# One batch of a selective scan in two token halves with a carried state, and an issue table for every batch

### Which function is being tuned?

```python
    def _L0_attn_ref(hidden_states, W_in, conv_w, conv_b, W_x, W_dt, dt_bias, A, D, W_out):
...
        def step(h, inp):
            dt_t, u_t, B_t, C_t = inp
            dA = jnp.exp(dt_t[..., None] * A)
            h = dA * h + (dt_t * u_t)[..., None] * B_t[:, None, :]
            return (h, jnp.einsum('bdn,bn->bd', h, C_t))
        _, ys = jax.lax.scan(step, h0, xs)
        y = ys.transpose(1, 2, 0) + D[:, None] * u
        y = y * jax.nn.silu(z)
        y = fwht(y.transpose(0, 2, 1))
        return jnp.einsum('ble,de->bld', y, W_out)
...
        def expert_step(acc, p):
            A1, B1, A3, B3, A2, B2, we = p
            h1 = base1 + xf @ A1.T @ B1.T * LORA_SCALE
            h3 = base3 + xf @ A3.T @ B3.T * LORA_SCALE
            act = jax.nn.silu(h1) * h3
            out = act @ w2.T + act @ A2.T @ B2.T * LORA_SCALE
            return (acc + we[:, None] * out, None)
...
    x = x + _L0_attn_ref(_layernorm(x, axis=-1), ...)
    x = x + _L0_xattn_ref(ctx_512, ctx_512, mask_SxS2_bk1, mask_BxS2_bf0, _layernorm(x, axis=-1), ...)
    x = x + _L0_ffn_ref(_layernorm(x, axis=-1), ...)
    return x
```

### What does the change do?

The scans are now listed as five units: batches 0 to 2 whole, 32 steps each, and batch 3 as two units of 16 steps, tokens 0 to 127 and 128 to 255. A step of a half takes four states of 128 tokens, so it has the same 512 columns. The state at token 127, times the decay of token 128, is kept (`carry_out`, GpSimd, one small operation per step of the first half) and added to the first input of each block of the second half (one more small GpSimd operation per step there); the decays of those tokens are made by four more ScalarE operations (`first_decays`), and a step of a half has four decay operations of 127 columns instead of two of 255. Every piece of a rest belongs to a unit and covers that unit's tokens: the rest of batch 3 is issued twice, on 128 tokens each, with 128-column matmuls. The beat is now an eighth of a step instead of half of one, and each front and each rest has a whole table of its own, so the order on every engine is new for all batches. The tables also put the norm, the first projections and the first part of the convolution of batch 1 into the front of batch 0, and the split of `w_x` and the Hadamard fold of `w_out` to its start. In the tables below, an age of 256 of a rest is the end of its unit's scan steps, and 8 is one step.

```diff
-SLOT = 2 * STEPS
-
-DECAY, INPUT, LOAD_B, TURN, WEIGH = -2, -3, -14, 11, 13
-LEAD = SLOT + 8
-TAIL = 194
-FIRST, LAST = -LEAD, BATCH * SLOT + TAIL
+SEGMENTS = ((0, 0, TT), (1, 0, TT), (2, 0, TT), (3, 0, 1), (3, 1, 1))
+STARTS = tuple(sum(s[2] for s in SEGMENTS[:i]) * STEPS // TT for i in range(len(SEGMENTS) + 1))
+UNITS = len(SEGMENTS)
+STEP_ALL = STARTS[-1]
+
+DECAY, INPUT, LOAD_B, CARRY, TURN, WEIGH = -8, -12, -56, 12, 44, 52
+PACE = 8
+LEAD = PACE * 3 * STEPS
+EARLY = PACE * STEPS
+TAIL = PACE * 160
+FIRST, LAST = -PACE * (STEPS + 4), PACE * STEP_ALL + TAIL
 
 
 AT = {
...
+AT_F0 = {
+    "pe.f_proj_x": (480, 481), "pe.f_turn": (480,), "pe.f_conv": (482, 482), "pe.f_proj_z": (480, 483),
+    "pe.f_xproj": (483, 483), "pe.f_cproj": (483,), "pe.f_dtproj": (483, 483), "act.f_norm": (480,),
...
+AT_R2 = {
+    "dve.ffn_gate": (448, 464, 468, 484, 492, 500, 500, 508, 516, 517, 524, 533), "dve.g_weights": (508,),
+    "dve.p_mask": (541,), "dve.e_out": (557,), "pool.n_rstd": (356,), "pe.a_scores": (340,), "act.a_qk": (192,),
...
+AT_R3 = {
...
+    "pe.ffn_lora": (425, 426, 426, 427, 428, 429, 429, 429, 430, 431, 432, 433), "pe.ffn_ranks": (434, 435, 436),
+    "dve.o_skip": (376, 388), "dve.o_x1": (396,), "dve.a_stats": (396,), "dve.a_gate": (404,), "dve.a_mask": (412,),
+    "dve.a_x2": (412,), "dve.n_stats": (412,), "dve.g_hot": (428,), "dve.g_top": (428,), "dve.g_select": (429,),
+    "dve.ffn_gate": (429, 430, 431, 432, 433, 434, 434, 434, 434, 435, 436, 437), "dve.g_weights": (428,),
...
+AT_R4 = {
...
+    "pe.ffn_lora": (309, 310, 310, 310, 311, 312, 312, 312, 313, 314, 314, 314), "pe.ffn_ranks": (314, 314, 315),
+    "dve.ffn_gate": (310, 310, 310, 310, 310, 310, 310, 310, 310, 310, 310, 310), "dve.g_weights": (308,),
...
+AT_F1 = {
+    "sp.x_load": (684,), "sp.b_store": (672,), "pe.f_turn": (226,), "pe.f_proj_x": (227, 227),
+    "pe.f_conv": (227, 580), "pe.f_proj_z": (564, 676), "pe.f_xproj": (652, 668), "pe.f_cproj": (684,),
...
+    "act.f_exp": (704, 720), "act.f_softplus": (736,), "pool.f_rstd": (225,), "dve.f_stats": (225,),
+    "dve.f_clip": (228, 528), "dve.f_conv": (568, 608), "dve.f_silu": (644, 644), "dve.f_uclip": (644, 644),
...
+        def states(k):
+
+            u, b, a0, na, g = segment(k)
+            blocks = 2 * TT // na
+            return b, blocks, blocks * g, slice(a0 * P, (a0 + na) * P)
...
+        def carries(k):
+
+            u, b, a0, na, g = segment(k)
+            return a0 + na < TT
...
+        def unit(u):
+
+            b, a0, na = SEGMENTS[u]
+            return b, range(a0, a0 + na), slice(a0 * P, (a0 + na) * P), slice(a0, a0 + na)
...
-            def ffn_base(b, f):
-
-                pe.wait_ge(s["n_xft"], b + 1)
-                bank, n = ffn_ps[f % 2], 2 * FT * b + 4 * (f // 2) + f % 2 + 1
+            def ffn_base(u, f):
+
+                b, tiles, cols, part = unit(u)
+                pe.wait_ge(s["n_xft"], u + 1)
+                bank, n = ffn_ps[f % 2], 2 * FT * u + 4 * (f // 2) + f % 2 + 1
                 take(bank, ("h_copy", n), ("h_gate", n))
                 for o, w in enumerate((w1, w3)):
                     for k in range(DK):
-                        mm(pair(bank, o), w[:, k, f * P:f * P + P], xf_t[:, k, :],
+                        mm(pair(bank, o)[:, cols], w[:, k, f * P:f * P + P], xf_t[:, k, cols],
                            start=(k == 0 and o == 0), stop=False, skip_group_check=True)
 
-            def ffn_lora(b, j):
-
...
+            def first_decays(k):
+
+                u, b, a0, na, g = segment(k)
+                act.wait_ge(s["f_dt"], 2 * b + 2)
+                for c in range(CT):
+                    last = go(first_decay[:, c, :], a_log[:, c, :], ACT.Exp,
+                              scale=dt[b % 2][:, c, (a0 + na) * P:(a0 + na) * P + 1])
+                last.then_inc(s["first_ready"], 1)
+
             def decays(k):
-                b, n, c = k // STEPS, (k // 4) % NP, k % 4
+
+                b, blocks, n, cols = states(k)
+                c = k % 4
                 act.wait_ge(s["f_dt"], 2 * b + c // 2 + 1)
                 act.wait_ge(s["pads_set"], 1)
                 if k >= 2:
                     act.wait_ge(s["scanned"], k - 1)
-                for j in range(2):
-
-                    last = go(pair(decay[k % 2], j)[:, 1:T], dt[b % 2][:, c, 1:T], ACT.Exp,
-                              scale=a_log[:, c, 2 * n + j:2 * n + j + 1])
+                bank = blocks_of(decay[k % 2][:, :], blocks)
+                if k >= 2 and states(k - 2)[1] < blocks:
+                    go(bank[:, 1::2, 0], magic[:, 0:2], ACT.Copy, scale=0.0)
+                for j in range(blocks):
+
+                    last = go(bank[:, j, 1:], dt[b % 2][:, c, cols][:, 1:], ACT.Exp, scale=a_log[:, c, n + j:n + j + 1])
                 last.then_inc(s["decay_ready"], 1)
 
-
...
-                b, g, c = k // STEPS, k // 4, k % 4
+
+                b, blocks, n, cols = states(k)
+                g, c = k // 4, k % 4
+                into = blocks_of(bu[:, k % 3, :], blocks)
                 pool.wait_ge(s[f"b_landed{g % BRING}"], 16 * (g // BRING + 1))
                 pool.wait_ge(s["f_dtu"], 2 * b + c // 2 + 1)
                 if k >= 3:
                     pool.wait_ge(s["scanned"], k - 2)
-                tt(bu[:, k % 3, :, :], b_rep[:, g % BRING, :, :], dtu[b % 2][:, c:c + 1, :].to_broadcast([P, 2, T]),
-                   ALU.mult).then_inc(s["bu_ready"], 1)
-
-            def o_gate(b, i):
-                pool.wait_ge(s["o_skip"], 2 * b + i + 1)
-                tt(yd[:, 2 * i:2 * i + 2, :], yd[:, 2 * i:2 * i + 2, :], zs[b % 2][:, 2 * i:2 * i + 2, :],
+                made = tt(into, blocks_of(b_rep[:, g % BRING, :], blocks),
+                          dtu[b % 2][:, c:c + 1, cols].to_broadcast([P, blocks, cols.stop - cols.start]), ALU.mult)
+                if not carried_into(k):
+                    made.then_inc(s["bu_ready"], 1)
+                else:
+                    made.then_inc(s["bu_made"], 1)
+                    pool.wait_ge(s["bu_made"], sum(carried_into(i) for i in range(k + 1)))
+                    pool.wait_ge(s["carried"], carry_count(k - STEPS // TT))
+                    tt(into[:, :, 0], into[:, :, 0], carry[:, c, n:n + blocks], ALU.add).then_inc(s["bu_ready"], 1)
+
+            def carry_out(k):
+
+                b, blocks, n, cols = states(k)
+                c = k % 4
+                pool.wait_ge(s["first_ready"], sum(carries(i) and not (i and carries(i - 1)) for i in range(k + 1)))
+                pool.wait_ge(s["scanned"], k + 1)
+                tt(carry[:, c, n:n + blocks], blocks_of(h[:, k % HRING, :], blocks)[:, :, P - 1],
+                   first_decay[:, c, n:n + blocks], ALU.mult).then_inc(s["carried"], 1)
+
+            def o_gate(u, i):
+
+                b, tiles, cols, part = unit(u)
+                pool.wait_ge(s["o_skip"], 2 * u + i + 1)
+                tt(yd[:, 2 * i:2 * i + 2, cols], yd[:, 2 * i:2 * i + 2, cols], zs[b % 2][:, 2 * i:2 * i + 2, cols],
                    ALU.mult).then_inc(s["o_gated"], 1)
...
+                    if carries(k - HRING):
+                        dve.wait_ge(s["carried"], carry_count(k - HRING))
+                ve.tensor_tensor_scan(h[:, k % HRING, :], decay[k % 2][:, :], bu[:, k % 3, :], 0.0,
                                       ALU.mult, ALU.add).then_inc(s["scanned"], 1)
 
             def weigh(k):
...
```

More of the change, by code:

```diff
@@ L13 @@
 from contextlib import ExitStack
+from itertools import accumulate
 import concourse.bass as bass
@@ L510, in turn_h @@
             def turn_h(k):
[L512 removed]
+                g, m = k // 4, k % 4
                 pe.wait_ge(s["scanned"], 4 * g + 4)
@@ L622, in ffn_lora @@
                               start=False, stop=True, skip_group_check=True)
                 last.then_inc(s["h_mm"], 1)
-            def ffn_ranks(b, part):
-                if part == 0:
-                    take(ffn_ps[0], ("p_mask", b + 1))
-                for f in range(2 * part, 2 * part + 2):
-                    pe.wait_ge(s["h_act"], 2 * FT * b + 4 * (f // 2) + f % 2 + 3)
-                    last = mm(ffn_ps[0][:, :], la2[:, f, :], aw[:, f, :, :], start=(f == 0), stop=(f == FT - 1))
-                if part == FT // 2 - 1:
-                    last.then_inc(s["p_mm"], 1)
@@ L635, in ffn_down, with ffn_ranks @@
-            def ffn_down(b, part):
-                a, half = part // 2, part % 2
-                if part == 0:
-                    take(ffn_ps[1], ("e_done", b + 1))
-                pe.wait_ge(s["h_sum"], FT * b + 3 * half + 3)
+            def ffn_ranks(u, third):
+                b, tiles, cols, part = unit(u)
+                if third == 0:
+                    take(ffn_ps[0], ("p_mask", u + 1))
+                for f in range(2 * third, 2 * third + 2):
+                    pe.wait_ge(s["h_act"], 2 * FT * u + 4 * (f // 2) + f % 2 + 3)
+                    last = mm(pair(ffn_ps[0])[:, :, cols], la2[:, f, :], aw[:, f, :, cols],
```

(139 more changed lines are left out.)

862 lines of the change are left out of this document (442 added, 420 removed).

### Where does the old version spend its time?

The page is one execution under the profiler, slowest core; times in us unless marked ns, Lnnn a source line. Parts: engine busy times, 40 slices in busy tenths (PEclk is TensorE's granted clock), DMA queues, the critical chain, the costliest instruction groups (busy, mean ns, idle before and its releaser), DMA issues. The chain is left out here.

```text
span 452.1 us, 6219 instructions
## 1 busy us (share of the span) xinstructions
PE 349.3 (77%) x1808; PEld 270.7 (60%) x1808; DVE 358.0 (79%) x562; ACT 239.1 (53%) x549; POOL 272.7 (60%) x293
## 2 busy tenths in 40 slices
PE   2766664875667593869979978689959879999996
PEld 1545443653556472758868756557735768758765
DVE  6551488999998979989999999998999995464221
ACT  3525876568676435688854666666443533122320
POOL 1501475565766454746999765489989726761681
PEclk9979688786597977589999999988998999999999
DMA  7912010020200030000000201101020000000000
GB/s 275 374 50 72 1 47 25 23 72 2 70 23 1 21 98 24 24 23 25 25 25 0 72 10 39 46 25 25 4 86 5 1 24 2 0 2 23 0 1 23
DMA packets 9409, 19.10 MB, mean 42 GB/s; under 512 B 1056, under 2 KB 4576, under 8 KB 9120
## 3 DMA queue, kind: packets, MB, share of 16 engines
q1 hardware_dynamic: 9376, 18.71, 12.4%
HBM read 17.59 MB, written 1.11 MB: 41 GB/s over the span
## 5 line engine op out<-in xcount | busy, mean ns | idle before, releaser
L990 POOL TENSOR_TENSOR bu<-b_rep,dtu 128x512 f32<-128x512 f32 x128 | 164.2, 1294 | 78.0 <-DVE h L1195 54.1
L1195 DVE TENSOR_TENSOR_SCAN h<-decay,bu 128x512 f32<-128x512 f32 x128 | 154.2, 1210 | 2.7 <-ACT decay L824 2.2
L824 ACT ACTIVATE decay<-dt,small 128x255 f32<-128x255 f32 x256 | 110.8, 468 | 65.0 <-DVE h L1195 64.4
L516 PE MATMUL h_t<-small,h 128*128 128x128 f32 x512 | 87.7, 308 | 39.6 <-DVE acc L1206 38.0
L516 PEld LDWEIGHTS h_t<-small,h 128*128 128x128 f32 x512 | 68.3, 160 | 59.3 <-issue 30.6
L1206 DVE SCALAR_TENSOR_TENSOR acc<-h_t,c_t,acc 128x512 f32<-128x512 f32 x120 | 87.6, 731 | 5.7 <-PE h_t L516 5.4
L1004 POOL TENSOR_TENSOR aw<-hg,h 128x256 f32<-128x256 f32 x48 | 35.8, 746 | 28.4 <-DVE hg L1312 28.0
L607 PE MATMUL work<-xf_t,ffn 128*128 128x256 f32 x192 | 47.8, 394 | 4.5 <-DVE hg L1312 4.2
L449 PE MATMUL work<-xn_t,w_in 128*128 128x256 f32 x128 | 41.4, 481 | 3.5 <-DVE dt_abs L1144 1.6
L885 ACT ACTIVATE ht<-work 128x256 f32<-128x256 f32 x48 | 18.1, 378 | 48.6 <-PE work L621 48.6
L607 PEld LDWEIGHTS work<-xf_t,ffn 128*128 128x128 f32 x192 | 36.4, 197 | 10.6 <-issue 5.7
(11 more groups left out here) (136 smaller groups left out, 501.2 us busy)
## 6 DMA issues: line engine op xcount, KB each, us to landing
b_rep<-b_rows SPq DMA_DIRECT2D x32, 256.0 KB, 3.2
ffn<-in_ffn SPq DMA_DIRECT2D x1, 3912.0 KB, 14.6
x_t<-in_x SPq DMA_DIRECT2D x4, 256.0 KB, 3.3
w_in<-in_w_in SPq DMA_DIRECT2D x1, 1024.0 KB, 6.4
x_res<-in_x SPq DMA_DIRECT2D x4, 256.0 KB, 2.8
out<-x SPq DMA_DIRECT2D x4, 256.0 KB, 2.2
h<-in_w_x SPq DMA_DIRECT2D x1, 544.0 KB, 7.3
aw<-in_w_out SPq DMA_DIRECT2D x1, 512.0 KB, 8.3
```

Source lines behind the costliest of these rows:

```text
L516: last = turn(h_t[k % 2][:, c * P:c * P + P], h[:, (4 * g + c) % HRING, n, a * P:a * P + P], ident[:, :])
L824: last = go(pair(decay[k % 2], j)[:, 1:T], dt[b % 2][:, c, 1:T], ACT.Exp, scale=a_log[:, c, 2 * n + j:2 * n + j + 1])
L990: tt(bu[:, k % 3, :, :], b_rep[:, g % BRING, :, :], dtu[b % 2][:, c:c + 1, :].to_broadcast([P, 2, T]), ALU.mult).then_inc(s["bu_ready"], 1)
L1195: ve.tensor_tensor_scan(h[:, k % HRING, :, :].rearrange("p n t -> p (n t)"), decay[k % 2][:, :], bu[:, k % 3, :, :].rearrange("p n t -> p ...
```

### How long did it take before?

| | value |
| --- | --- |
| median of 3 runs | 452.72 us (447.75 to 454.05) |
| the profiled execution, its time and its span | 453.93 us, 452.1 us |
| TensorE matmul busy | 349.3 us (77%), 1808 instructions |
| VectorE busy | 358.0 us (79%), 562 instructions |
| GpSimd busy | 272.7 us (60%), 293 instructions |
| ScalarE busy | 239.1 us (53%), 549 instructions |
| 128 scans on VectorE (L1195), 120 sums (L1206) | 154.2 us, 87.6 us |
| 128 scan inputs on GpSimd (L990) | 164.2 us |

### Did it help?

Faster: a run takes 4.0% less time than it did.

| | before | after |
| --- | --- | --- |
| median device time | 452.04 us (447.75 to 454.05, 4 runs) | 433.63 us (432.51 to 434.38, 4 runs) |
| the profiled execution, its time and span | 453.93 us, 452.1 us | 433.68 us, 431.9 us |
| up to the first scan's start | 54.1 us | 54.8 us |
| from there to the last scan's end | 318.0 us | 306.4 us |
| from there to the end | 80.0 us | 70.7 us |

The ratio is 0.9603, with a 95% interval of 0.9529 to 0.9677: the kernel became 4.0% faster. (The median of before is that of all four runs now known.) The time is inside the predicted range, 4.4 us under the predicted 438. The gain stands in two stretches of similar size, 11.6 us among the scans and 9.3 us behind them, and none of it ahead of the first scan.

A forecast was written before the change was run, and what follows sets the result against it. The prediction took VectorE to bound the scans and TensorE the end behind them. It summed 452.7 - 12 (end) - 3 (start) + 2 (scans) = 439.7, taken as 438 us for filled idle time; range 425 to 453, 8 times in 10.

The forecast's parts named there:

- The end, forecast 12 us shorter: Behind the last scan, where TensorE limits: moved feed-forward and a shorter last chain, less new waits, make it 12 us shorter.
- about 13 us of the third batch's matmuls: End: most of the third batch's feed-forward is issued ahead of the last scan, so about 13 us of matmuls leave.
- the halved last chain: End: halved rank pass, and second half's routing and attention under the first's feed-forward, shorten the chain by some 3 us.
- waits take 4 back: Last half: smaller matmuls leave TensorE waiting on ScalarE, VectorE and GpSimd, about 4 us back.
- three or four blocks: Third batch's feed-forward blocks said to leave the end, each 1.9 us and its low-rank passes besides, about 13 us.
- The scans, forecast 2 us longer: Among the scans: moved gates and sums on a full VectorE cost about 2 us.
- the first sentence of the argument: Between first and last scan VectorE is the limit: 59.65 us busy of 60, TensorE at 50.76, GpSimd at 42.08.
- some idle time among the scans: Among the scans: a finer order should also fill some idle time, so 438 us was taken instead of 439.7.
- The start, forecast 3 us shorter: Ahead of the first scan: batch 1's earlier projection removes VectorE's 4.58 us idle before a clip; 3 us saved, net.
- the longer front of the first batch: Start: batch 0's front gets longer, a deduction already inside the 3 us saving, with no size of its own.
- The strongest rival, GpSimd as the limit: Fourth batch's scan: GpSimd may become the limit and stretch it by 20 us, 458 us; slower overall got 0.09.

### Why was the prediction right on the time and wrong on where it comes from?

**The main cause.** Two separate gains make the 4.0%. The new order takes VectorE's idle time out of the stretch of the scans: in the profiled executions that stretch fell from 318.0 to 306.4 us, VectorE's idle time in it from 15.8 to 6.4. All of that gain lies in the scans of the first two batches. And the third batch's feed-forward, issued ahead of the last scan, takes 9.5 us of matmuls out of the end, where TensorE is the limit: 74.3 to 64.8 us busy, and the end 80.0 to 70.7. A kernel with the new order but with the last batch whole and the third batch's feed-forward late took 443.9 us against 452.3 of the kernel before, ratio 0.984 (0.977 to 0.991); its scans took 305.7 us and its end 80.5. The whole change has 0.960 (0.953 to 0.968). So by the medians some 8 us of the gain belong to the order and some 9 to 10 to the halves with the early feed-forward. In single profiled executions the shares are less even, since these differ by 2 to 4 us from the medians.

**The end, forecast 12 us shorter: right in mechanism, 2.7 us too large.** The prediction said that TensorE limits the end, that about 13 us of the third batch's matmuls leave it, that the halved last chain gives 3 more, and that waits take 4 back. Measured: 9.5 us left, and TensorE's idle time went from 5.7 to 5.9 us. The term that was mis-sized is the first, 13 for 9.5: of the "three or four blocks" that it counted three left the end, since behind the last scan the third batch starts four blocks before the change and one after. The 3 and the 4 can't be told apart; what can be seen is that idle time stayed.

**What the prediction did not see at the end: the early feed-forward needs the halves.** It added the early feed-forward and the halves as terms of a sum. With the early feed-forward alone (the last batch whole) nearly the same work left the end, 65.9 us of matmuls remained, but the end took 83.8 us and the kernel 449.6, no faster than before, and slower than the 443.9 with that feed-forward late: the attention of the last batch had been covered by the third batch's feed-forward, and without it TensorE stood still for 8.93 us at one place and 17.9 us in all. That holds for the one order that was run. With the halves alone, all other batches in the old order, the kernel took 460.1 us, ratio 1.020; how much of that is the untuned order of the halves stays open, so that the halves need the early feed-forward in turn is not shown. In the change the third batch's last passes still run between the scores and the norm of the first half (370.7 to 379.5), and the first half's feed-forward between those of the second (391.4 to 399.1), where TensorE's longest wait was 0.45 us.

**The scans, forecast 2 us longer: wrong, they became 11.6 us shorter.** The failing step is the first sentence of the argument: that VectorE is the limit between the first scan and the last was read from one window, 240 to 300, with 59.65 us busy of 60. Almost all of that window lies in the third batch's scans, and the first two batches' are not like it. VectorE was busy for 63.9 of 68.3 us over the first batch's scans and for 79.1 of 86.5 over the second's: 11.8 of its 15.8 idle us lay in these two, where it waited for a projection (clip), for turned states (sums), for decays and for scores. The forecast kept "some idle time among the scans" as a rounding of 1.7 us. In the change these two stretches took 61.4 and 79.0 us, 14.4 less together. The 2 us for moved work on a full VectorE did come, in the scans of the third and the fourth batch: they became 2.8 us longer together (163.2 to 166.0), with VectorE busy for 161.6 instead of 159.2 us. The first batch's part of the gain is largely the early front of the second batch (next paragraph); which pieces of the new order make the second batch's 7.5 us was not taken apart.

**The start, forecast 3 us shorter: wrong in place, and paid elsewhere.** The wait of 4.58 us ahead of a clip is gone, but the first scan starts at 54.8 instead of 54.1. The failing term is the longer front of the first batch, which the prediction took off as part of its 3 us: VectorE got what it needs from ScalarE for the first batch's step sizes at 51.1 instead of 46.4 us, and those 4.7 us took the place of the wait. On one chip kernels with the old order at the start had their first scan at 52.2 and 52.6 us, with the new one at 52.0 and 52.2, so by itself the order moved it by 0.6 us at most. The early front of the second batch pays later: with the setup and the first two fronts put back to the old order the first 16 scans took 33.1 us, as before, and in the change 25.9; the first batch's scans took 66.2 instead of 61.4, the whole stretch of scans was 2.3 to 4.5 us longer than in two executions of the change, and the kernel took 436.1 us against 433.6 and 435.3.

**The strongest rival, GpSimd as the limit: it did not come.** The prediction gave 458 us if carries and pairs made GpSimd the limit over the fourth batch's scans. GpSimd was indeed busy for 72.9 of 77.5 us there (61.1 of 76.4 before), but VectorE had 75.4 of 77.5, and waited for GpSimd's inputs once, for 0.26 us. So these scans grew by 1.1 us and not by 20. Each of the two operations of a carry took about 0.2 us. With the order of before around them, the halves made the scans 2.2 us longer (320.2 against 318.0), no more than single profiles differ by.

**Why the total still came out.** Predicted were -12, -3 and +2, then 1.7 off for idle time; the profiled stretches gave -9.3, +0.7 and -11.6. The forecast came within 5 us of the time since a gain among the scans, where it had a loss, made up for two overrated ones. The sum was right by luck in its parts, and right by argument only at the end.

The Trainium skill, "Perfetto Trace Analysis", Optimization Strategy, says that kernels can have several regimes with different most-contended engines, and that interleaving those regimes may improve performance. This trace agrees for the whole change: VectorE is busy for 300.0 of 306.4 us among the scans and TensorE for 64.8 of 70.7 behind them, and the 9.5 us came from moving work of the second stretch into the first. With the last batch whole the same move gained nothing (449.6 us).

### What carries over to other kernels?

Before you call an engine the limit of a stretch, read its busy time in windows over the whole stretch: an average of 95%, and one full window of 60 us, hid 15.8 us of idle time here, most of it in the first half. Work that can move out of a bound stretch may be what covers another chain there; move it only with something that takes its place, such as the first half of the next batch. And compare stretches, not only totals: a kernel of 450.0 us (the last batch whole, the rests of the last two batches in the old order) had the full gain up to its 104th scan and lost it in two waits, of 3.80 and 4.12 us, at a seam between old and new tables.

### What did the runs show of the hardware?

- With the last batch whole and the early feed-forward TensorE stood still for 8.93 us. Its granted clock was 0.69 of full speed over the 9 us of that wait and 0.56 over the 9 us behind it, where eight 128x256 matmuls took 3.75 us. In the kernel before the same eight, without such a wait ahead of them, took 1.99 us at full clock. So this wait was followed by matmuls at the lower of the two levels, 1.2 instead of 2.4 GHz, and cost more than its own length.
- Busy time can hide a wait. In the kernel before a VectorE operation on 128x2 elements took 1.07 us, and ended when a GpSimd operation beside it did (335.62 + 1.26 = 336.88, 335.83 + 1.07 = 336.90). After the change the same operation took 0.16 us in another batch, where no GpSimd operation ran beside it. The timeline of before:

```profile
335.62 1.26 POOL L990 TENSOR_TENSOR bu<-b_rep,dtu 128x512 f32<-128x512 f32 x1
335.83 1.07 DVE L1243 SCALAR_TENSOR_TENSOR a_nm<-a_mx,a_rs 128x2 f32<-128x2 f32 x1
```

and of after, where GpSimd was idle for 2.80 us up to 244.53:

```profile
243.03 0.16 DVE L1484 SCALAR_TENSOR_TENSOR a_nm<-a_mx,a_rs 128x2 f32<-128x2 f32 x1
...
244.53 1.27 POOL L1179 TENSOR_TENSOR bu<-b_rep,dtu 128x512 f32<-128x512 f32 x1 [2.80 <-DVE h L1424]
```

The Trainium skill, "SBUF — State Buffer", Who interferes with whom, says that only a port pair that VectorE and GpSimd share causes contention, that it is an exclusive lock, and that a VectorE instruction with two SBUF inputs contends with a GpSimd instruction that reads SBUF. These rows agree with it, 1.07 us beside such an instruction and 0.16 us without; that the ports are the cause, no run here shows.
